# Loading the last stage's first heads, gating rows and low output weights during the stage before it

## The chip, the cores and the metric

The kernel runs on one core of a Trainium2 chip. The metric is the time of one execution in device microseconds. Work is spread over TensorE (PE, matrix products), VectorE (DVE), ScalarE (ACT), GpSimd (POOL) and SyncE (SP, which here only waits and issues DMAs, all through one queue).

## The reference

A gated block of a transformer over 16 sequences of 256 tokens of width 256, with 16 heads of 64:

```python
x = x + tanh(g_xattn) * cross_attention(layernorm(x), ctx, mask)        # 16 heads
y = layernorm(x)
q, k = rope(y @ Wq), rope(y @ Wk)                                       # per head
gv, go = gate(y, Wsel_v), gate(y, Wsel_o)      # sigmoid, the 2 best of 8 experts per head kept
v = einsum('bsd,bhse,hedp->bhsp', y, gv, Wv)                            # value experts
o = softmax(q k^T / 8) v
src2 = einsum('bhsp,bhse,hepd->bsd', o, go, Wo)                         # output experts
src = ln1(y + src2); src = ln2(src + relu(src @ W1 + b1) @ W2 + b2)
x = x + tanh(g_ffn) * src
```

## The kernel before, in words

Every float32 product is made of three float16 products of high and low parts (`product`, line 130). The program has three stages, each a block of its own with a barrier of all engines at its end; results go from stage to stage through scratch tensors in DRAM.

- `phase_cross_attention`: the cross attention of all 16 batches. Beside it the expert weights are split into `b_split`, an SBUF tensor named `expert_weights` of [128, 2, 16, 1312] float16, with a high and a low half of 16 chunks each. Chunk n holds the value experts of head n and a sixteenth of the columns for q, k and the gates.
- `phase_expert_attention`: for each batch (i) eight steps (s), one for a pair of heads; g = 8i + s. In step g TensorE transposes the probabilities of pair g, makes the scores of pair g+1, the expert values of pair g+1 (jobs "v", four products), transposes q and k of pair g+2, does an extra projection of the next batch (jobs "p", "sel", "xT"), and weighs the values of pair g. ScalarE copies the heads of pair g to `headsT`, a buffer of two pairs, at the end of the step (`read_heads`, line 1161). SP stores it every second step (`store_heads`, line 815), and before ScalarE writes pair g (g even) it waits until the store of the two pairs before has landed. `scores(g)` waits until the heads of pair g-1 are read, since it writes their bank. SP's order is written out by hand: in each batch loads of x at s = 0, stores of heads at s = 2, 4, 6 and at the end, at s = 3 the store of a chunk of low output weights (line 843), at the end the store of the gates (line 850). At the stage's end SP waits for all stores.
- `phase_output_ffn`: for each batch 16 steps n, two for a pair of heads (j = n / 2). VectorE multiplies heads by four experts' gating rows into a PSUM bank (`scale`, line 1587), ScalarE casts the product to its high part (line 1690), VectorE subtracts to get the low part (`scaled_low`, line 1594), and TensorE accumulates 24 matmuls (`accumulate`, tile `c_acc`). VectorE's order is scale(n+1), then scaled_low(n), up to four steps ahead of TensorE. The feed forward of the batch before is put in between. After batch 0's steps the weights w1 and w2 are cast and subtracted (`weights`), and batch 1 begins.
- SP's part of the last stage: the gating rows of a pair (1 MiB in two DMAs, each of a row broadcast to 64 partitions, line 1464) go to one of four slots; the rows of pair 4 wait until slot 0 has been read (`gates_of`). The stage starts with the loads of heads, four pairs of gating rows, and the low output weights (4 MiB, line 1481).

In the last stage, `expert_weights` is used again: for w1, w2, `hidden`, `scaled` and the slots of `gates`; heads and the low output weights have tensors of their own. The high output weights (`output_weights`) are made during the second stage.

Of the kernel before, what the change touches and what calls it, by code (L numbers as in the profile page):

```python
# [13 lines left out]
P = 128  # L14
B = 16
# [629 lines left out]
    pass  # L645


def setup(nc, ctx, g_xattn, g_ffn):

    t = Shared()  # L650
    t.ident = ctx.enter_context(nc.sbuf_tensor("ident", [P, P], F32))
    t.minus_half = ctx.enter_context(nc.sbuf_tensor("minus_half", [P, 2], F32))
    t.gates = ctx.enter_context(nc.sbuf_tensor("gates", [P, 3], F32))
    t.settled = ctx.enter_context(nc.semaphore("settled"))
    t.order = ctx.enter_context(nc.sbuf_tensor("order", [P, E], F32))
    with ExitStack() as inner:
        raw = inner.enter_context(nc.sbuf_tensor("gates_raw", [P, 2], F32))
        loaded = inner.enter_context(nc.semaphore("gates_loaded"))
        tanh_done = inner.enter_context(nc.semaphore("tanh_done"))
        zeroed = inner.enter_context(nc.semaphore("zeroed"))  # L660
        block = inner.enter_context(nc.Block())

        @block.sync
        def _(sp):
            sp.dma_start(raw[:, 0:1], g_xattn.partition_broadcast(P)).then_inc(loaded, 16)
            sp.dma_start(raw[:, 1:2], g_ffn.partition_broadcast(P)).then_inc(loaded, 16)

        @block.gpsimd
        def _(pool):
            nc.gpsimd.memset(t.ident[:], 0.0).then_inc(zeroed, 1)  # L670
            nc.gpsimd.memset(t.minus_half[:], -0.5)
            for e in range(E):
# [12 lines left out]


def phase_expert_attention(nc, t, x1_dram, src_dram, headsT_dram, gateT_dram, low_dram, rope, weights, next_source,
                           next_high):


    with ExitStack() as ctx:
# [108 lines left out]
        def _(sp):  # L800
# [17 lines left out]
            def load_next(i):  # L818
                sp.dma_start(raw_next[:], next_source[i, :, :]).then_inc(next_loaded, 16)

            load_x(0)
            load_x(1)
            sp.dma_start(cos_sb[:], rope["cos"]).then_inc(rope_loaded, 16)
# [5 lines left out]
            for i in range(B):  # L829
                store_heads_at = {2: 0, 4: 2, 6: 4}  # L830
                for s in range(PAIRS):
                    if s == 0 and i + 2 < B:
                        sp.wait_ge(src_stored[i % 2], 16 * (i // 2) + 16)
                        settle(sp, t)
                        wait_done(sp, "xT", i, 0, 0)
                        settle(sp, t)
                        load_x(i + 2)
                    if s in store_heads_at:
                        store_heads(PAIRS * i + store_heads_at[s])
                    if s == 3:  # L840
                        sp.wait_ge(next_done, i + 1)
                        settle(sp, t)
                        sp.dma_start(low_dram[i, :, :], next_low[:]).then_inc(low_stored, 16)
                        if i + 1 < B:
                            load_next(i + 1)
                        if i + 2 < B:
                            store_src(i + 2)
                wait_read(sp, "gT", i, 1, 0)
                settle(sp, t)
                sp.dma_start(gateT_dram[i, :, :], gateT[:]).then_inc(gateT_stored, 16)  # L850
                store_heads(PAIRS * i + PAIRS - 2)
# [513 lines left out]
                weigh_values(g)  # L1365


def phase_output_ffn(nc, t, x1_dram, src_dram, headsT_dram, gateT_dram, low_dram, out, w,
                     wo_high, ffn_space):


    with ExitStack() as ctx:
        sb, bank, sem = scope(nc, ctx, "c")
        wo_low = sb("output_low", [P, B, CC], F16)
        wo = [half[:].rearrange("p n (m d) -> p (n m) d", d=D) for half in (wo_high, wo_low)]

        flat = ffn_space[:].rearrange("p k n m -> p (k n m)")
        ffn_w = flat[:, 0:4 * DC * FF].rearrange("p (w k n) -> p w k n", w=2, k=2)
        w1 = ffn_w[:, 0].rearrange("p k (c f) -> p k c f", c=DC)
        w2 = ffn_w[:, 1].rearrange("p k (c d) -> p k c d", c=FC)  # L1380
        EXPERTS, SLOTS, DEEP = E // 2, 4, 4
        raw = sb("raw", [P, 2, DC * FF])
        b1 = sb("b1", [P, FC])
        rows = {k: sb(k, [P, D]) for k in ("ln1_g", "ln1_b", "ln2_g", "ln2_b", "b2")}
        headsT = sb("headsT", [P, PAIRS, S])
        src = sb("src", [P, ST, D])
        x1 = sb("x1", [P, ST, D])
        h1 = sb("h1", [P, ST, D])
# [4 lines left out]
        at = 4 * DC * FF  # L1393
        hidden = flat[:, at:at + 2 * FC * S].rearrange("p (k f s) -> p k f s", k=2, f=FC)
        at += 2 * FC * S
        scaled = flat[:, at:at + DEEP * 2 * EXPERTS * S].rearrange("p (n k e s) -> p n k e s", n=DEEP, k=2, e=EXPERTS)
        at += DEEP * 2 * EXPERTS * S
        gates = flat[:, at:at + 2 * SLOTS * E * S].bitcast(F32).rearrange("p (n e s) -> p n e s", n=SLOTS, e=E)
# [9 lines left out]
        low_loaded = [sem(f"low_loaded{n}") for n in range(4)]  # L1408
        w_split = sem("w_split")
        heads_loaded = [sem("heads_loaded0"), sem("heads_loaded1")]  # L1410
        gates_loaded = [sem(f"gates_loaded{n}") for n in range(SLOTS)]
# [40 lines left out]

        @block.sync
        def _(sp):
            def load_heads(i, half):

                sp.dma_start(headsT[:, 4 * half:4 * half + 4, :], headsT_dram[i, :, 4 * half:4 * half + 4, :])\
                    .then_inc(heads_loaded[half], 16)

            def load_gates(i, j):  # L1460

                rows = gateT_dram[i, :, :].rearrange("(j k e) s -> j k (e s)", k=2, e=E)
                for k in range(2):
                    sp.dma_start(gates[k * DH:(k + 1) * DH, j % SLOTS].rearrange("p e s -> p (e s)"),  # L1464
                                 rows[j, k].partition_broadcast(DH)).then_inc(gates_loaded[j % SLOTS], 16)

            def load_src(i):
                sp.dma_start(src[:], src_dram[i, :, :].rearrange("(t p) d -> p t d", p=P)).then_inc(src_loaded, 16)

# [5 lines left out]
                settle(sp, t)  # L1475
                sp.dma_start(out[i, :, :].rearrange("(t p) d -> p t d", p=P), x1[:]).then_inc(stored, 16)

            load_heads(0, 0)
            for j in range(SLOTS):
                load_gates(0, j)  # L1480
                sp.dma_start(wo_low[:, 4 * j:4 * j + 4, :], low_dram[4 * j:4 * j + 4, :, :].rearrange("n p m -> p n m"))\
                    .then_inc(low_loaded[j], 16)
            load_heads(0, 1)
            load_src(0)
            load_x1(0)
            for n, name in enumerate(("w1", "w2")):
# [7 lines left out]
            def gates_of(i, j):  # L1494

                sp.wait_ge(gated, STEPS * i + PER * (j - SLOTS) + PER)
                settle(sp, t)
                load_gates(i, j)

            def during(i, residual=True, result=True, more=True):  # L1500

# [14 lines left out]
                if more:  # L1516
                    sp.wait_ge(gated, STEPS * i + STEPS // 2)
                    settle(sp, t)
                    load_heads(i + 1, 0)
# [4 lines left out]
                    load_heads(i + 1, 1)  # L1524
                    gates_of(i + 1, SLOTS - 1)

            during(0, False, False)
# [251 lines left out]
def build(nc, x, ctxT, mask, g_xattn, g_ffn, a_wq, a_wk, a_wv, a_wo, b_weights, c_wo, ln1_g, ln1_b,  # L1779
# [6 lines left out]
    with ExitStack() as ctx:  # L1786
        def sb(name, shape, dt=F32):
# [6 lines left out]
        phase_cross_attention(nc, t, x, ctxT, mask, x1_dram, {"wq": a_wq, "wk": a_wk, "wv": a_wv, "wo": a_wo},  # L1794
                              b_weights, b_split)
        c_high = sb("output_weights", [P, B, CC], F16)
        phase_expert_attention(nc, t, x1_dram, src_dram, headsT_dram, gateT_dram, low_dram,
                               {"cos": rope_cos, "sin": rope_sin}, b_split, c_wo, c_high)
        phase_output_ffn(nc, t, x1_dram, src_dram, headsT_dram, gateT_dram, low_dram, out,
                         {"w1": w1, "w2": w2, "b1": b1, "ln1_g": ln1_g, "ln1_b": ln1_b, "ln2_g": ln2_g,  # L1800
                          "ln2_b": ln2_b, "b2": b2}, c_high, b_split)


def rope_tables():
# [49 lines left out]
```

## Time and profile before

| | us |
|---|---|
| median of 3 runs | 3043.28 (3040.71 to 3044.26) |
| the profiled execution, its own time | 3041.05 |
| its span | 3039.3 |
| first stage, about | 0 to 750 |
| second stage, about | 750 to 2106 |
| last stage | 2106.2 to 3039.3 |

Busy over the span: TensorE 94%, VectorE 81%, ScalarE 52%, GpSimd 41%. A timeline row has the start, the time, engine, line, operation, what it writes and reads, and in brackets how long its engine was idle before it and who released it. SPq rows are the issuing of DMAs by SP, not the transfers.

### The profile page before, as it was taken

What the parts mean: (1) busy time and instruction counts of PE and PEld (TensorE: products, weight loads), DVE (VectorE), ACT (ScalarE), POOL (GpSimd) and SP (SyncE); (2) the same over time, 40 slices, a digit from 0 to 9 for tenths busy, and PEclk for the clock granted to TensorE, in tenths of its full rate; (3) what the DMA queues carried; (4) which work ended last, traced back from release to release, by engine and by line L of the source; (5) the groups of instructions that cost most, each with busy time, mean ns of one, the idle gap of its engine ahead of it and who ended that gap; (6) DMA issues with size and microseconds to landing.
All of it is one profiled execution on the core that took longest, in us unless ns stands there. A gap on an engine that the chain in (4) does not pass through costs nothing. (4 is left out here: it accounts for less than half of the span.)

```text
span 3039.3 us, 59817 instructions
## 1 busy us (share of the span) xinstructions
PE 2845.2 (94%) x23360; PEld 1975.3 (65%) x23360; DVE 2449.3 (81%) x4170; ACT 1569.4 (52%) x3741; POOL 1245.5 (41%) x1411
## 2 busy tenths in 40 slices
PE   6999999997899999999999999997799999999997
PEld 4777777775455555555555555554688888888886
DVE  6888888886788888888888888885687888888875
ACT  6777777776344444444444444443244343443433
POOL 2443444343355555555555555554022221222222
PEclk9999999999899999999999999998899999999999
DMA  3111111111000011011011000003988787887881
GB/s 105 38 49 52 40 49 47 50 38 38 25 25 29 30 34 34 25 34 34 31 34 34 31 28 26 27 27 90 257 186 198 173 200 180 190 196 173 201 188 46
DMA packets 94871, 250.20 MB, mean 82 GB/s; under 512 B 10240, under 2 KB 55936, under 8 KB 78208
## 3 DMA queue, kind: packets, MB, share of 16 engines
q1 hardware_dynamic: 94592, 246.39, 32.0%
q8 instruction: 186, 3.05, 0.5%
q14 instruction: 93, 0.76, 0.1%
HBM read 210.70 MB, written 35.65 MB: 81 GB/s over the span
## 5 line engine op out<-in xcount | busy, mean ns | idle before, releaser
L130 PE MATMUL b_shared<-expert_weights,b_srcT 128*128 128x512 f16 (+1 forms) x4032 | 904.9, 376 | 51.8 <-DVE b_mixed L1031 38.4
L130 PEld LDWEIGHTS b_shared<-expert_weights,b_srcT 128*128 128x128 f16 x4032 | 379.1, 98 | 498.1 <-DVE b_mixed L1031 64.4
L130 PE MATMUL c_acc<-output_weights,expert_weights 128*128 128x256 f16 x4096 | 683.4, 274 | 0.0
L130 PE MATMUL c_acc<-c_output_low,expert_weights 128*128 128x256 f16 x2048 | 561.6, 274 | 21.5 <-DVE expert_weights L1594 21.5
L1690 ACT CAST expert_weights<-c_gated 128x1024 f16<-128x1024 f32 x256 | 259.1, 1012 | 538.7 <-DVE c_gated L1587 317.9
L872 POOL TENSOR_TENSOR b_partial<-b_mixed 128x512 f32<-128x512 f32 x256 | 369.3, 1443 | 246.6 <-DVE b_mixed L1031 231.7
L328 POOL TENSOR_SCALAR a_probs<-a_probs,a_inv_sum 128x256 f32<-128x256 f32 x512 | 258.1, 522 | 437.6 <-DVE a_inv_sum L380 437.6
L130 PEld LDWEIGHTS c_acc<-output_weights,expert_weights 128*128 128x128 f16 x4096 | 403.1, 98 | 50.4 <-issue 0.3
L1170 ACT ACTIVATE b_probs<-b_pair,b_neg_max 128x256 f32<-128x256 f32 x512 | 238.7, 474 | 378.0 <-DVE b_neg_max L1038 378.0
L1594 DVE TENSOR_TENSOR expert_weights<-c_gated,expert_weights 128x1024 f16<-128x1024 f32 x256 | 312.2, 1220 | 101.8 <-ACT expert_weights L1690 97.3
L1587 DVE TENSOR_TENSOR c_gated<-expert_weights,c_headsT 128x1024 f32<-128x1024 f32 x256 | 323.0, 1262 | 58.0 <-DMA expert_weights<-gateT_scratch 42.5
L1031 DVE TENSOR_TENSOR b_mixed<-b_shared,b_gate 128x512 f32<-128x512 f32 x512 | 344.0, 681 | 0.8 <-PE b_shared L130 0.8
L476 ACT ACTIVATE a_probs<-a_probs,a_neg_max 128x256 f32<-128x256 f32 x512 | 256.1, 501 | 125.7 <-DVE a_neg_max L372 125.7
L149 DVE SCALAR_TENSOR_TENSOR b_probsT<-b_pair,b_probsT 128x1024 f16<-128x1024 f32 x128 | 156.1, 1220 | 107.7 <-ACT b_probsT L1180 107.4
L130 PEld LDWEIGHTS c_acc<-c_output_low,expert_weights 128*128 128x128 f16 x2048 | 201.5, 98 | 47.6 <-DVE expert_weights L1594 23.5
L372 DVE CUSTOM_DVE_ANT_0 a_probs<-a_score,a_mask 128x256 f32<-128x256 f32 x512 | 194.2, 417 | 18.5 <-PE a_score L140 18.5
L888 POOL TENSOR_TENSOR b_v<-b_partial,b_v 128x256 f16<-128x256 f32 x128 | 97.0, 758 | 256.6 <-ACT b_v L1188 256.6
L1570 POOL TENSOR_TENSOR expert_weights<-c_relu,expert_weights 128x512 f16<-128x512 f32 x64 | 101.1, 1580 | 198.2 <-ACT expert_weights L1710 198.2
L878 POOL TENSOR_TENSOR b_partial<-b_partial 128x512 f32<-128x512 f32 x128 | 177.3, 1385 | 10.0
L1180 ACT CAST b_probsT<-b_pair 128x1024 f16<-128x1024 f32 x128 | 129.5, 1012 | 84.2 <-PE b_pair L1310 84.2
L1148 ACT ACTIVATE b_qk<-b_shared 128x512 f32<-128x512 f32 x128 | 76.5, 597 | 186.1 <-PE b_shared L130 186.1
L149 DVE SCALAR_TENSOR_TENSOR b_qkT<-b_shared,b_qkT 128x512 f16<-128x512 f32 x128 | 88.3, 690 | 98.3 <-ACT b_qkT L1136 98.3
(135 smaller groups left out, 4776.1 us busy)
## 6 DMA issues: line engine op xcount, KB each, us to landing
expert_weights<-gateT_scratch SPq DMA_DIRECT2D x256, 512.0 KB, 11.6
headsT_scratch<-b_headsT SPq DMA_DIRECT2D x64, 256.0 KB, 2.4
c_headsT<-headsT_scratch SPq DMA_DIRECT2D x32, 512.0 KB, 11.5
a_raw_next<-in_b_weights SPq DMA_DIRECT2D x16, 656.0 KB, 4.1
b_raw_next<-in_c_wo SPq DMA_DIRECT2D x16, 512.0 KB, 4.2
a_x_in<-in_x SPq DMA_DIRECT2D x16, 256.0 KB, 4.4
a_ctx_raw<-in_ctxT SPq DMA_DIRECT2D x16, 256.0 KB, 4.6
a_mask<-in_mask SPq DMA_DIRECT2D x16, 256.0 KB, 2.7
```

What stands on the lines that cost most here:

```text
L130: mm = nc.tensor.matmul(out, lhs(a), rhs(b), start=(first and n == 0), stop=(last and n == len(PASSES) - 1))
L149: return nc.vector.scalar_tensor_tensor(out=dst, in0=src, scalar=scale, in1=high, op0=ALU.mult, op1=ALU.subtract)
L328: step = nc.gpsimd.tensor_scalar(probs[:, g % 2, k, qt, :], probs[:, g % 2, k, qt, :], inv_sum[:, g % 2, k * ST + qt:k * ST + qt + 1], 1.0 ...
L372: step = nc.vector.tensor_tensor_reduce(out=probs[:, g % 2, k, qt, :], in0=score[k][:, qt * S:(qt + 1) * S], in1=mask_sb[:, i % 2, qt, :], ...
L476: step = nc.scalar.activation(probs[:, g % 2, k, qt, :], probs[:, g % 2, k, qt, :], ACT.Exp, bias=neg_max[:, g % 2, k, qt:qt + 1], scale=-1.0,
L872: nc.gpsimd.tensor_tensor(partial[:, k], mixed[:, k, :, 0:4, :], mixed[:, k, :, 4:8, :], ALU.add)\
L878: nc.gpsimd.tensor_tensor(summed[:, :, 0:2, :], summed[:, :, 0:2, :], summed[:, :, 2:4, :], ALU.add)\
L1031: nc.vector.tensor_tensor(mixed[:, k, st], shared[b][:].rearrange("p (e d) -> p e d", e=E), gv[:, st, h, :].unsqueeze(2).broadcast_to([P, ...
L1170: step = nc.scalar.activation(probs[:, g % 2, k, qt, :], pair_ps[g % 2][:, lo:lo + S], ACT.Exp, bias=neg_max[:, g % 2, 2 * k + qt:2 * k + ...
L1587: nc.vector.tensor_tensor(gated_heads[n % 2][:].rearrange("p (e s) -> p e s", e=EXPERTS), gates[:, j % SLOTS, half * EXPERTS:(half + 1) * ...
L1594: nc.vector.tensor_tensor(scaled[:, n % DEEP, LO].rearrange("p e s -> p (e s)"), gated_heads[n % 2][:], scaled[:, n % DEEP, HI].rearrange( ...
L1690: nc.scalar.copy(scaled[:, n % DEEP, HI].rearrange("p e s -> p (e s)"), gated_heads[n % 2][:])\
```

## The change

The new class `OutputSpace` lays heads, four slots of gating rows and the low output weights over `expert_weights` itself: heads (8 KiB per partition, chunks 0 to 3) and gating rows (the next 32 KiB, chunks 3 to 15) over the high half, low output weights (32 KiB, chunks 0 to 12) over the low half. It is made before the second stage and holds the loading functions and their semaphores. In the last batch of the second stage SP calls `prefetch(s)` in each step; it waits until the projection of q and k (s = 0) or the values of the pair s+1 (s = 1 to 6) are done, so that heads 0 to 2s+3 are no longer read, and loads into their chunks. The last stage starts without these loads; w1, w2, `hidden` and `scaled` get tensors of their own.

```diff
+class OutputSpace:
+    GROUPS, SLOTS = 4, 4
+    def __init__(self, nc, ctx, space, headsT_dram, gateT_dram, low_dram):
+        flat = [space[:, k].rearrange("p n m -> p (n m)") for k in (HI, LO)]
+        size = PAIRS * S * 2
+        self.headsT = flat[HI][:, 0:size].bitcast(F32).rearrange("p (j s) -> p j s", j=PAIRS)
+        self.gates = flat[HI][:, size:size + 2 * self.SLOTS * E * S].bitcast(F32)\
+            .rearrange("p (n e s) -> p n e s", n=self.SLOTS, e=E)
+        self.wo_low = flat[LO][:, 0:B * CC].rearrange("p (n m) -> p n m", m=CC)
...
+    def load_heads(self, sp, i, half):
...
+    def load_gates(self, sp, i, j):
...
+    def load_low(self, sp, n):
+        m = B // self.GROUPS
+        sp.dma_start(self.wo_low[:, m * n:m * n + m, :],
+                     self.low_dram[m * n:m * n + m, :, :].rearrange("n p m -> p n m")).then_inc(self.low_loaded[n], 16)
@@ phase_expert_attention, block.sync
+            def prefetch(s):
+                if s == 0:
+                    wait_done(sp, "p", B - 1, 3, 1)
+                    settle(sp, t)
+                elif s < PAIRS - 1:
+                    wait_done(sp, "v", PAIRS * (B - 1) + s + 1, 1, 1)
+                    settle(sp, t)
+                if s == 0:
+                    space.load_heads(sp, 0, 0)
+                    space.load_heads(sp, 0, 1)
+                    space.load_low(sp, 0)
+                if s == 2:
+                    space.load_gates(sp, 0, 0)
+                    space.load_low(sp, 1)
+                if s == 3:
+                    space.load_gates(sp, 0, 1)
+                    space.load_low(sp, 2)
+                if s == 5:
+                    space.load_gates(sp, 0, 2)
+                    sp.wait_ge(low_stored, 16 * B)
+                    settle(sp, t)
+                    space.load_low(sp, 3)
+                if s == 6:
+                    space.load_gates(sp, 0, 3)
...
+                    if i == B - 1:
+                        prefetch(s)
@@ phase_output_ffn
-        wo_low = sb("output_low", [P, B, CC], F16)
-        headsT = sb("headsT", [P, PAIRS, S])
+        ffn_w = sb("ffn_w", [P, 2, 2, DC * FF], F16)
+        hidden = sb("hidden", [P, 2, FC, S], F16)
+        scaled = sb("scaled", [P, DEEP, 2, EXPERTS, S], F16)
...
-            load_heads(0, 0)
-            for j in range(SLOTS):
-                load_gates(0, j)
-                sp.dma_start(wo_low[:, 4 * j:4 * j + 4, :], low_dram[4 * j:4 * j + 4, :, :].rearrange("n p m -> p n m"))\
-                    .then_inc(low_loaded[j], 16)
-            load_heads(0, 1)
             load_src(0)
             load_x1(0)
```

## Rows read from the trace of the kernel before

**Rows 1.** Busy time by stretches: us, then PE, PEld, DVE, ACT, POOL, clock, DMA

```profile
2103.00:2119.00 16.00, 0.00 (x0) 0.00 (x0) 3.54 (x3) 2.33 (x3) 0.52 (x1) 0.50 0.79 213
2119.00:2163.00 44.00, 24.00 (x173) 18.67 (x174) 17.23 (x15) 7.08 (x7) 1.84 (x2) 0.77 1.03 282
...
2220.00:2277.00 57.00, 55.93 (x512) 49.83 (x510) 48.35 (x54) 24.99 (x34) 13.84 (x11) 1.00 0.77 174
```

**Rows 2.** Waits in 2103 to 2165: total us, times, longest

```profile
DVE c_gated L1587 <- DMA expert_weights<-gateT_scratch: 41.4, 5, 16.3
```

**Rows 3.** Order of time on SP, the last stage: start, us of issue

```profile
2106.23 0.32 SPq L1457 DMA_DIRECT2D c_headsT<-headsT_scratch  x1
...
2126.51 1.18 SPq L1468 DMA_DIRECT2D c_src<-src_scratch  x1
...
2146.79 6.61 SPq L1464 DMA_DIRECT2D expert_weights<-gateT_scratch  x8
...
2251.34 0.38 SPq L1468 DMA_DIRECT2D c_src<-src_scratch  x1
...
2960.00 0.38 SPq L1468 DMA_DIRECT2D c_src<-src_scratch  x1
```

**Rows 4.** Order of time on VectorE, GpSimd and TensorE, batch 0 of the last stage

```profile
2115.43 2.37 DVE L1587 TENSOR_TENSOR c_gated<-expert_weights,c_headsT 128x1024 f32<-128x1024 f32 x2 [14.71 <-DMA expert_weights<-gateT_scratch]
...
2138.85 1.23 DVE L1587 TENSOR_TENSOR c_gated<-expert_weights,c_headsT 128x1024 f32<-128x1024 f32 x1 [3.09 <-DMA expert_weights<-gateT_scratch]
...
2159.90 1.23 DVE L1587 TENSOR_TENSOR c_gated<-expert_weights,c_headsT 128x1024 f32<-128x1024 f32 x1 [16.29 <-DMA expert_weights<-gateT_scratch]
...
2176.87 1.23 DVE L1587 TENSOR_TENSOR c_gated<-expert_weights,c_headsT 128x1024 f32<-128x1024 f32 x1
...
2182.65 4.48 DVE L149 SCALAR_TENSOR_TENSOR expert_weights<-c_raw,expert_weights 128x2048 f16<-128x2048 f32 x2
...
2155.57 0.93 POOL L1554 TENSOR_SCALAR c_ln_g<-c_ln_g,gates 128x256 f32<-128x256 f32 x1 [48.81 <-DMA c_b<-in_b]
...
2119.02 0.61 PE L1731 MATMUL c_acc<-c_zeros 128*128 128x512 f16 x1 [16.14 <-DVE expert_weights L1594]
...
2133.43 0.28 PE L130 MATMUL c_acc<-c_output_low,expert_weights 128*128 128x256 f16 x1 [2.43 <-DVE expert_weights L1594]
...
2189.51 0.38 PE L1731 MATMUL c_acc<-c_zeros 128*128 128x512 f16 x1 [0.52 <-issue]
```

**Rows 5.** The chain that ended last, in order of time: start, us

```profile
2215.32 2.62 PE c_acc L130 x24
```

**Rows 6.** Short stretches of TensorE alone: us, busy (matmuls), clock, DMA share, GB/s

```profile
2119.00:2122.00 3.00, 2.98 (x14) 0.50 0.97 208
...
2134.00:2137.00 3.00, 3.00 (x18) 0.53 1.03 221
2137.00:2140.00 3.00, 3.00 (x26) 0.90 0.98 290
```

**Rows 7.** DMA issues: count, KB each, median us from issue to landing

```profile
headsT_scratch<-b_headsT SPq DMA_DIRECT2D x64, 256.0 KB, 2.4
...
b_src<-x_scratch SPq DMA_DIRECT2D x16, 256.0 KB, 3.1
...
c_x<-x_scratch SPq DMA_DIRECT2D x16, 256.0 KB, 6.4
```

**Rows 8.** Order of time in the second stage's last batch

```profile
2068.73 2.75 PE L130 MATMUL b_shared<-expert_weights,b_srcT 128*128 128x512 f16 x12
...
2080.64 0.37 ACT L1161 COPY b_headsT<-b_pair 128x256 f32<-128x256 f32 x1 [1.18 <-PE b_pair L1322]
...
2081.50 0.83 PE L1297 MATMUL b_pair<-b_qkT 64*128 64x256 f16 x12
...
2085.29 2.75 PE L130 MATMUL b_shared<-expert_weights,b_srcT 128*128 128x512 f16 x12
...
2097.73 1.01 ACT L1180 CAST b_probsT<-b_pair 128x1024 f16<-128x1024 f32 x1 [0.59 <-PE b_pair L1310]
```

More of the change, by code:

```diff
@@ L645 @@
     pass
+class OutputSpace:
[7 more added lines that the diff above has]
+        self.wo_low = flat[LO][:, 0:B * CC].rearrange("p (n m) -> p n m", m=CC)
+        self.headsT_dram, self.gateT_dram, self.low_dram = headsT_dram, gateT_dram, low_dram
+        self.heads_loaded = [ctx.enter_context(nc.semaphore(f"heads_loaded{n}")) for n in range(2)]
+        self.gates_loaded = [ctx.enter_context(nc.semaphore(f"gates_loaded{n}")) for n in range(self.SLOTS)]
+        self.low_loaded = [ctx.enter_context(nc.semaphore(f"low_loaded{n}")) for n in range(self.GROUPS)]
+    def load_heads(self, sp, i, half):
+        sp.dma_start(self.headsT[:, 4 * half:4 * half + 4, :], self.headsT_dram[i, :, 4 * half:4 * half + 4, :])\
+            .then_inc(self.heads_loaded[half], 16)
+    def load_gates(self, sp, i, j):
+        rows = self.gateT_dram[i, :, :].rearrange("(j k e) s -> j k (e s)", k=2, e=E)
+        for k in range(2):
+            sp.dma_start(self.gates[k * DH:(k + 1) * DH, j % self.SLOTS].rearrange("p e s -> p (e s)"),
+                         rows[j, k].partition_broadcast(DH)).then_inc(self.gates_loaded[j % self.SLOTS], 16)
+    def load_low(self, sp, n):
+        m = B // self.GROUPS
+        sp.dma_start(self.wo_low[:, m * n:m * n + m, :],
+                     self.low_dram[m * n:m * n + m, :, :].rearrange("n p m -> p n m")).then_inc(self.low_loaded[n], 16)
 def setup(nc, ctx, g_xattn, g_ffn):
@@ L687, in phase_expert_attention @@
 def phase_expert_attention(nc, t, x1_dram, src_dram, headsT_dram, gateT_dram, low_dram, rope, weights, next_source,
-                           next_high):
+                           next_high, space):
     with ExitStack() as ctx:
@@ L1365, in _, with phase_output_ffn @@
                 weigh_values(g)
-def phase_output_ffn(nc, t, x1_dram, src_dram, headsT_dram, gateT_dram, low_dram, out, w,
-                     wo_high, ffn_space):
+def phase_output_ffn(nc, t, x1_dram, src_dram, out, w, wo_high, space):
     with ExitStack() as ctx:
         sb, bank, sem = scope(nc, ctx, "c")
-        wo_low = sb("output_low", [P, B, CC], F16)
-        wo = [half[:].rearrange("p n (m d) -> p (n m) d", d=D) for half in (wo_high, wo_low)]
-        flat = ffn_space[:].rearrange("p k n m -> p (k n m)")
-        ffn_w = flat[:, 0:4 * DC * FF].rearrange("p (w k n) -> p w k n", w=2, k=2)
+        wo = [half.rearrange("p n (m d) -> p (n m) d", d=D) for half in (wo_high[:], space.wo_low)]
+        headsT, gates = space.headsT, space.gates
+        heads_loaded, gates_loaded, low_loaded = space.heads_loaded, space.gates_loaded, space.low_loaded
+        ffn_w = sb("ffn_w", [P, 2, 2, DC * FF], F16)
         w1 = ffn_w[:, 0].rearrange("p k (c f) -> p k c f", c=DC)
         w2 = ffn_w[:, 1].rearrange("p k (c d) -> p k c d", c=FC)
-        EXPERTS, SLOTS, DEEP = E // 2, 4, 4
+        EXPERTS, SLOTS, DEEP = E // 2, space.SLOTS, 4
         raw = sb("raw", [P, 2, DC * FF])
@@ L1407, in phase_output_ffn @@
         ffn_loaded, w_high = sem("ffn_loaded"), sem("w_high")
-        low_loaded = [sem(f"low_loaded{n}") for n in range(4)]
         w_split = sem("w_split")
-        heads_loaded = [sem("heads_loaded0"), sem("heads_loaded1")]
-        gates_loaded = [sem(f"gates_loaded{n}") for n in range(SLOTS)]
         src_loaded, x1_loaded = sem("src_loaded"), sem("x1_loaded")
@@ L1454, in _ @@
         def _(sp):
[L1455 to L1465, printed above, removed]
             def load_src(i):
@@ L1497, in gates_of @@
                 settle(sp, t)
-                load_gates(i, j)
+                space.load_gates(sp, i, j)
             def during(i, residual=True, result=True, more=True):
@@ L1518, in during @@
                     settle(sp, t)
-                    load_heads(i + 1, 0)
+                    space.load_heads(sp, i + 1, 0)
                     for j in range(SLOTS - 1):
@@ L1523, in during @@
                     settle(sp, t)
-                    load_heads(i + 1, 1)
+                    space.load_heads(sp, i + 1, 1)
                     gates_of(i + 1, SLOTS - 1)
@@ L1796, in build @@
         c_high = sb("output_weights", [P, B, CC], F16)
+        space = OutputSpace(nc, ctx, b_split, headsT_dram, gateT_dram, low_dram)
         phase_expert_attention(nc, t, x1_dram, src_dram, headsT_dram, gateT_dram, low_dram,
-                               {"cos": rope_cos, "sin": rope_sin}, b_split, c_wo, c_high)
-        phase_output_ffn(nc, t, x1_dram, src_dram, headsT_dram, gateT_dram, low_dram, out,
+                               {"cos": rope_cos, "sin": rope_sin}, b_split, c_wo, c_high, space)
+        phase_output_ffn(nc, t, x1_dram, src_dram, out,
                          {"w1": w1, "w2": w2, "b1": b1, "ln1_g": ln1_g, "ln1_b": ln1_b, "ln2_g": ln2_g,
-                          "ln2_b": ln2_b, "b2": b2}, c_high, b_split)
+                          "ln2_b": ln2_b, "b2": b2}, c_high, space)
 def rope_tables():
```

6 lines of the change are left out of this document (removed).

## The prediction

> **What bounds the kernel now.** I read the view of busy time by stretches first. TensorE is busy nearly all the time inside the stages, but not at the start of the last one: of the 16 us from 2103 it has none, of the 44 us from 2119 only 24.00, and from 2220 on it has 55.93 of 57 [rows 1]. In the two poor stretches the DMA engines stand at a share of 0.79 and 1.03, in the good one at 0.77. Then the waits: in 2103 to 2165 VectorE waited 41.4 us, in five pieces, for gating rows [rows 2]. The order of time shows the same. The first instruction of the last stage is a load at 2106.23 (T0 from here on) [rows 3]. VectorE's first multiplication starts at 2115.43, TensorE at 2119.02 after 16.14 us of idling. VectorE's step 6 starts at 2138.85, but step 8 only at 2159.90, because its gating rows are queued behind low weights, heads, src, x1, w1, w2 and the row vectors [rows 4]. TensorE reaches batch 1 at 2189.51, 83.28 us after T0 [rows 4]. From there on it is the bound: the chain shows its steps of 24 matmuls at 2.62 us each [rows 5], and the src loads of batches 2 and 15, at 2251.34 and 2960.00, are 54.51 us apart per batch [rows 3]. So batch 0 of the last stage is bound by the load queue and everything behind it is shifted rigidly by what batch 0 takes.
>
> **The change, in the last stage.** Gone from the queue after T0 are heads (1 MiB), gating rows of pairs 0 to 3 (4 MiB) and low weights (4 MiB). What is left for TensorE is:
> - Fill. From VectorE's first multiplication to TensorE's first matmul it was 2119.02 - 2115.43 = 3.59 us [rows 4], two multiplications, a cast beside them and one subtraction. VectorE now has its data at T0, so TensorE starts at T0 + 3.6.
> - Step 0 runs cold. The granted clock was 0.50 in 2119 to 2122 after the gap, the lower of its two levels (1.2 of 2.4 GHz) [rows 6], and the array idles about 7 us here. 25 matmuls at twice 0.109 us (2.62/24) are 5.3 us. The other 15 steps take 15 x 2.62 = 39.3 us. VectorE makes a step in (2176.87 - 2159.90)/7 = 2.42 us [rows 4], less than 2.62, so it isn't late.
> - Together: TensorE begins batch 1 at T0 + 3.6 + 5.3 + 39.3 = T0 + 48.2, against T0 + 83.3: **35.1 us less**.
>
> This holds if the loads that remain keep up. Between step 6's rows and the last row vector (POOL starts at 2155.57) the queue moved 4.64 MiB (low weights 1, heads 0.5, src and x1 0.5, w1 and w2 2, vectors 0.64) in 16.7 us, 3.6 us per MiB [rows 4]; gating rows alone need 2159.90 - 2155.57 = 4.3 us for 1 MiB. I take 4.7, as heads and rows of pair 0, 1.5 MiB, took 9.2 us from T0 (3.1 us until data moves, 1.4 for heads, 4.7 for gates). In front of pair 4's rows there are now src, x1, w1, w2 and five vectors, 3.14 MiB: they end at T0 + 3.1 + 11.3 = 14.4, pair 4 lands at T0 + 19.1, pairs 5 to 7 at 23.8, 28.5, 33.2, then half the next heads (1.4) and the next pair 0 at 39.3. VectorE queues step 7's subtraction behind step 8's multiplication; TensorE wants step 7 at T0 + 8.9 + 6 x 2.62 = 24.6, so pair 4 must be there by 24.6 - 2.45 = 22.2. Slack is 3.1 us, and grows, as two steps take 5.24 us and a pair's rows 4.7. The next pair 0 goes to VectorE at 39.3: two instructions (2.45), both weight subtractions (4.48 [rows 4]), two more (2.45) give 48.7, half a microsecond after TensorE is ready. I book -35.0.
>
> **The change, in the second stage.** Fourteen loads of 0.5 or 1 MiB, 9 MiB in all, and eight waits go into SP's queue of batch 15. Their issue costs nothing by itself (0.32 us for the load of T0 [rows 3], on an SP that mostly waits in this stage). Loads of the burst of step 0 end by about 2057, before anything is wanted. Behind SP's new waits stand the stores of head pairs, for which ScalarE waits before it overwrites the store's buffer two steps later, and TensorE's scores and ScalarE's casts stand behind that copy. A store landed 2.4 us after issue in an empty queue, but a c_x load of equal size takes 6.4 us behind 1 MiB of gating rows, where the like b_src load takes 3.1 [rows 7]. I read this as one queue served in order. Two bursts of 2 MiB (gating rows and low weights; a pair of them took (2138.85 - 2115.43)/3 = 7.8 us [rows 4]) meet a store:
> - Step 3's burst is released when the values of step 124 are done, 2068.73 + 2.75 = 2071.5 [rows 8], with the previous burst (from 2063.2) and the last low store still moving until 2073.4 to 2074.8 (first data 1.7 to 3.1 us after issue, the one from the store's 2.4 less its transfer). It ends at 2081.3 to 2082.7 and the store of pairs 2 and 3, issued behind it, lands at 2082.0 to 2083.3. The copy that waits ran at 2080.64, and TensorE's scores behind it at 2081.50 [rows 8]: with 0.4 us for the copy, 0.9 to 2.3 us late.
> - Step 5's burst is released at 2085.29 + 2.75 = 2088.0; its store lands 10.2 to 11.6 us later, 2098.3 to 2099.7, and after the copy the cast of 2097.73 [rows 8] starts 1.0 to 2.4 us late. The normalised gates and the last product hang on it.
> - Step 6's 1 MiB ends before the last stores are issued: nothing.
>
> That is 1.9 to 4.7 us, TensorE being full in these steps, and each stall can drop its clock: after the gap of 2.43 us before 2133.43 [rows 4] the grant was 0.53 in 2134 to 2137 [rows 6], worth up to 1.7 us once. Bounds are therefore 0 (the store overtakes) and 6.4; nothing here can gain, since no step of TensorE waits for a load in this batch. I take 4.0, nearer the in-order row. By the Trainium skill, DMA: Bandwidth & Descriptors (section Queues, rings and completion order), SP's DMAs use one ring per DMA engine and descriptors are taken up in ring order, which speaks against putting stores behind big loads; by that rule the second stage loses the 1.9 to 4.7 us above. The same section adds that a later DMA may complete before an earlier one; the c_x row, 3.3 us above its like, agrees with waiting in line.
>
> The engines aren't booked as slowed by the loads: at a DMA share of 0.77 TensorE still was busy 55.93 of 57 us at the full clock [rows 1].
>
> **Sum.** -35.0 + 4.0 = -31.0 us. The profiled execution took 3041.05 us for a span of 3039.3, 2.2 us under the median; the change is the same shift for both, so the median 3043.28 becomes 3012.3.
>
> **Rivals.**
> - *Stores aren't held up.* If stores interleave with loads the 4.0 goes, and if the clock comes back earlier than in the old cold start up to 2.5 more: 3008.3, at best 3005.8. For it: nothing but the possibility that a small DMA overtakes. Against: the c_x row.
> - *Batch 0 stays bound by loads.* If all remaining loads move at the gating rows' 4.7 us per MiB, pair 4 lands at T0 + 22.6 (0.4 late), the next pair 0 at 43.8 to 44, and batch 1 starts at 53.2: 5 us of the gain go, 3017.3. If SP issues src to the last vector as slowly as before, 2146.79 - 2126.51 = 20.3 us [rows 3], pair 4 lands at 28.1 and the next pair 0 at 49.3; batch 1 starts at 58.6, 10.4 us late: 3022.7. Against it: those issues stood behind 6.5 MiB in a full queue, which is empty now.
> - *The change only moves the wait.* Were the last batch of the second stage to give back nearly all (every burst and store serialised with the steps, 7.8 us times four bursts, 31 us), the time would be 3040 to 3045. Against: loads pass beside computing in all later batches.
> - *Slower: the clock stays down.* The stall near 2081.5 puts TensorE at 1.2 GHz; if the grant stayed at 0.50 through the rest of batch 15 (some 20 us of TensorE work) and batch 0 of the last stage (39.3), that costs 59 us, against 31 gained: 3071. It decides once the low clock covers over 31 us of work. Against: it came back after each gap, by 2140 after the one of 2133.43, with 0.90 in 2137 to 2140 [rows 6].
>
> **How the numbers follow.** Forecast as worked out, 3009 to 3016: 0.56. Stores not held up: 0.17. Loads still bind: 0.21. Wait only moved: 0.03. Slower: 0.03. The range 3005.0 to 3024.0 takes in the first three, with the bounds 0 and 6.4 of the stores and 10.4 of the loads, and leaves out the last two and the tails of the rest. Within 0.2% is what a measurement of this kernel can't tell from no change: 3037.2 to 3049.4. So faster 0.94, same 0.03, slower 0.03.
>
> **What would show it.** In the profile after: TensorE's first c_acc matmul 3.6 us behind the stage's first load, 48 us to batch 1, waits of VectorE for gating rows below 4 us. In batch 15, ScalarE's copies of heads for steps 124 and 126 waiting for a headsT store, the stage's end 2 to 6 us later than before against its batch start, and stores landing after 9 us instead of 2.4. The forecast fails if pair 4's rows land past T0 + 22, if those stores land in 2 to 3 us, or if batches 2 to 15 change their 54.5 us.

## The result and the profile after

The changed kernel took 3013.74 us (median of 4, 3011.68 to 3015.79) against 3043.33 us before: the ratio is 0.9908, with a 95% interval of 0.9893 to 0.9922. In us that is 28.0 (23.7 to 32.6) by the ratio and 29.6 by the medians. The profiled execution has a span of 3009.9 us, against 3039.3, 29.4 less.

The stretches of [rows 1], after, from the view of busy time by stretches:

```profile
2103.00:2119.00 16.00, 7.25 (x38) 4.68 (x39) 10.13 (x11) 4.86 (x8) 1.19 (x2) 0.50 0.57 180
2119.00:2163.00 44.00, 42.39 (x387) 37.63 (x386) 39.72 (x33) 18.68 (x17) 2.28 (x2) 1.00 1.03 234
```

TensorE is busy 42.39 us of the 44 where it was 24.00, and the DMA engines are as full as before (1.03). The waits in 2103 to 2165, which answer to [rows 2]:

```profile
DVE c_gated L1624 <- DMA expert_weights<-gateT_scratch: 3.5, 2, 2.8
```

41.4 us of waiting for gating rows became 3.5. The order of time on all engines, which answers to [rows 3, 4, 8]:

```profile
2062.65 0.37 ACT L1226 COPY b_headsT<-b_pair 128x256 f32<-128x256 f32 x1 [1.17 <-PE b_pair L1387]
...
2070.15 1.09 SPq L674 DMA_DIRECT2D expert_weights<-gateT_scratch  x2
2071.29 0.58 SPq L680 DMA_DIRECT2D expert_weights<-output_low_scratch  x1
2071.99 0.43 SPq L852 DMA_DIRECT2D headsT_scratch<-b_headsT  x1
...
2082.11 0.37 ACT L1226 COPY b_headsT<-b_pair 128x256 f32<-128x256 f32 x1 [4.07 <-DMA headsT_scratch<-b_headsT]
...
2082.62 0.83 PE L1362 MATMUL b_pair<-b_qkT 64*128 64x256 f16 x12 [2.48 <-ACT b_headsT L1226]
...
2101.41 0.37 ACT L1226 COPY b_headsT<-b_pair 128x256 f32<-128x256 f32 x1 [4.73 <-DMA headsT_scratch<-b_headsT]
...
2110.16 0.37 SPq L1511 DMA_DIRECT2D c_src<-src_scratch  x1
...
2113.87 0.61 PE L1768 MATMUL c_acc<-c_zeros 128*128 128x512 f16 x1 [7.02 <-DVE c_scaled L1631]
...
2126.68 1.38 POOL L1591 TENSOR_SCALAR c_ln_g<-c_ln_g,gates 128x256 f32<-128x256 f32 x1 [15.99 <-DMA c_b<-in_b]
...
2131.22 1.23 DVE L1624 TENSOR_TENSOR c_gated<-expert_weights 128x1024 f32<-128x1024 f32 x1 [2.83 <-DMA expert_weights<-gateT_scratch]
...
2151.24 1.23 DVE L1624 TENSOR_TENSOR c_gated<-expert_weights 128x1024 f32<-128x1024 f32 x1 [0.69 <-DMA expert_weights<-gateT_scratch]
...
2160.37 0.38 PE L1768 MATMUL c_acc<-c_zeros 128*128 128x512 f16 x1 [1.61 <-issue]
```

Two marks cut this stretch into parts that can be compared from one execution to the next: the start A of ScalarE's copy of heads in step 122 of the second stage, before any store is late, and the start C of batch 1 of the last stage. Between them lies T0, the last stage's first load. Before, A is the row

```profile
2064.07 0.37 ACT L1161 COPY b_headsT<-b_pair 128x256 f32<-128x256 f32 x1 [1.18 <-PE b_pair L1322]
```

so A to T0 took 2106.23 - 2064.07 = 42.16 us, and now takes 2110.16 - 2062.65 = 47.51: **5.35 us lost**. T0 to C took 83.28 and now takes 2160.37 - 2110.16 = 50.21: **33.07 us won**. The rest of the stage is 849.5 us against 849.8 (848.9 to 851.0 over the profiles of all runs below). This execution also reached A 1.42 us earlier than the one before, which isn't the change. 33.07 - 5.35 + 0.3 + 1.42 = 29.4, the whole difference of the spans.

### The profile page after: what moved, and what is told of

The parts are those of the page before. It is cut to its first block and busy times, and to the rows that moved or that the text cites. A ratio compares the mean times of both kernels' runs of the same rounds, so it can differ in the third digit from the quotient of the medians.

```text
span 3009.9 us, 59825 instructions
## 1 busy us (share of the span) xinstructions
PE 2838.4 (94%) x23360; PEld 1972.7 (66%) x23360; DVE 2446.3 (81%) x4170; ACT 1568.8 (52%) x3741; POOL 1249.8 (42%) x1411
## 5 line engine op out<-in xcount | busy, mean ns | idle before, releaser
L130 PE MATMUL c_acc<-output_weights,c_scaled 128*128 128x256 f16 x4096 | 678.9, 273 | 0.0
L130 PE MATMUL c_acc<-expert_weights,c_scaled 128*128 128x256 f16 x2048 | 559.4, 273 | 1.5 <-DVE c_scaled L1631 1.5
L1727 ACT CAST c_scaled<-c_gated 128x1024 f16<-128x1024 f32 x256 | 259.1, 1012 | 504.5 <-DVE c_gated L1624 286.5
L130 PEld LDWEIGHTS c_acc<-output_weights,c_scaled 128*128 128x128 f16 x4096 | 401.6, 98 | 49.1 <-issue 0.3
L1631 DVE TENSOR_TENSOR c_scaled<-c_gated,c_scaled 128x1024 f16<-128x1024 f32 x256 | 312.3, 1220 | 102.0 <-ACT c_scaled L1727 97.5
L1624 DVE TENSOR_TENSOR c_gated<-expert_weights 128x1024 f32<-128x1024 f32 x256 | 321.9, 1258 | 24.9 <-PEq L728 5.6
L130 PEld LDWEIGHTS c_acc<-expert_weights,c_scaled 128*128 128x128 f16 x2048 | 200.8, 98 | 25.7 <-DVE c_scaled L1631 2.3
L1607 POOL TENSOR_TENSOR c_hidden<-c_relu,c_hidden 128x512 f16<-128x512 f32 x64 | 101.1, 1579 | 193.0 <-ACT c_hidden L1747 193.0
## 6 DMA issues: line engine op xcount, KB each, us to landing
expert_weights<-gateT_scratch SPq DMA_DIRECT2D x256, 512.0 KB, 11.8
```

Source lines behind the costliest of these rows:

```text
L130: mm = nc.tensor.matmul(out, lhs(a), rhs(b), start=(first and n == 0), stop=(last and n == len(PASSES) - 1))
L1624: nc.vector.tensor_tensor(gated_heads[n % 2][:].rearrange("p (e s) -> p e s", e=EXPERTS), gates[:, j % SLOTS, half * EXPERTS:(half + 1) * ...
L1631: nc.vector.tensor_tensor(scaled[:, n % DEEP, LO].rearrange("p e s -> p (e s)"), gated_heads[n % 2][:], scaled[:, n % DEEP, HI].rearrange( ...
L1727: nc.scalar.copy(scaled[:, n % DEEP, HI].rearrange("p e s -> p (e s)"), gated_heads[n % 2][:])\
```

## The experiments

For each run the time is given, and where the argument needs them A to T0 and T0 to C of its profile. C is read from batch 1's first matmul, the c_zeros row; except in the better version it comes 7.90 or 7.91 us before the src load of batch 1. All ratios are to the kernel before on the same chip.

**Layout only.** Nothing is loaded ahead; the loads stand at the start of the last stage as before, into the new places.

```diff
-                    if i == B - 1:
-                        prefetch(s)
...
+            space.load_heads(sp, 0, 0)
+            for j in range(SLOTS):
+                space.load_gates(sp, 0, j)
+                space.load_low(sp, j)
+            space.load_heads(sp, 0, 1)
             load_src(0)
```

> The new layout with no load moved: heads, gating rows and low weights are loaded at the start of the last stage in the old order. My theory (the whole gain is batch 0's loads): 3043.3 within 0.2%, TensorE reaches batch 1 at 83.3 us after the stage's first load, and the second stage's last batch has no wait for a store. Rival (part of the gain is from tiles of their own for the products' parts and w1, w2, away from the tensor that DMAs write): below 3037, with TensorE's or VectorE's steps of the last stage shorter than 2.62 and 2.42 us.

Measured: 3042.88 us, ratio 1.000 (0.999 to 1.001). A to T0 is 42.15, and batch 1 starts 85.69 us after T0. The new layout is worth nothing by itself; the gain is the loads'. T0 to C is 2.4 us longer than in the profile of before, with the same loads in the same order. As the times of the two kernels agree, I take this as the spread of this stretch from one execution to another; repeated profiles of the kernel before would be needed to show it.

**Half of the move.** Low weights not loaded ahead but in front of src and x1:

```diff
-                    space.load_low(sp, 0)
...
+            for j in range(SLOTS):
+                space.load_low(sp, j)
             load_src(0)
```

> The changed kernel, with the low output weights (4 MiB) not loaded ahead but at the start of the last stage, in front of src and x1; heads and gating rows still ahead. The second stage's bursts are 1 MiB then, a store behind one lands after 5 to 6 us, in time: the last stage starts 42.2 to 43 us after the copy of step 122, 5 us less than in the changed kernel. Batch 0: TensorE's first matmul waits for a quarter of the low weights (T0 + 3.1 + 2.9), and pair 4's rows come 11 to 12.5 us later than now, at T0 + 32 to 34, where they were wanted by 22.2: batch 1 begins at 60 to 63 us instead of 50.2. Time 3013.7 - 5 + 11.5 = 3020, within 2 us. Rival (moving the gating rows is all that counts, since VectorE waited for them alone): 3009.

Measured: 3016.78 us, ratio 0.9907 (0.989 to 0.9923). A to T0 is 42.13, so bursts of 1 MiB hold up no copy, though the two stores behind them landed 7.5 and 6.6 us after issue and not 5 to 6. VectorE waits for pair 4:

```profile
2106.60 2.38 SPq L680 DMA_DIRECT2D expert_weights<-output_low_scratch  x4
...
2135.50 1.23 DVE L1620 TENSOR_TENSOR c_gated<-expert_weights 128x1024 f32<-128x1024 f32 x1 [10.03 <-DMA expert_weights<-gateT_scratch]
```

These rows come 28.9 us after T0, not the 32 to 34 that I expected, and C is at 59.4, not 60 to 63: 4 MiB of low weights delay them by 7.8 us, 2 us per MiB, and the time is 3 us under what I had said. The rival, 3009, is out by more than 7 us. The same for the gating rows, by the same edit (`load_gates` in place of `load_low`):

> The changed kernel, with the four pairs' gating rows (4 MiB) loaded at the start of the last stage instead of ahead; heads and low weights still ahead. The bursts ahead of stores are 1 MiB of low weights: no copy of heads waits, the last stage starts 42.2 us after the copy of step 122, as without the change. VectorE starts when pair 0's rows are there, about 7 us after the stage's start, and TensorE 3.6 us behind it. Gating rows take 4.7 us per MiB, so pair 4's come 18.8 us later than the 21.1 us of the changed kernel, at T0 + 40: batch 1 begins at 67 to 69 us. Together with the run that left the low weights late (59.4 us), the two halves of the move should add up to the whole: 83.3 - 50.2 = 33.1 against (83.3 - 68) + (83.3 - 59.4) = 39, less the 6 us that one of them alone would leave hidden behind TensorE. Time 3013.7 - 5.4 + 18 = 3026, within 2.

Measured: 3026.46 us, ratio 0.9941 (0.9922 to 0.996); A to T0 42.13, T0 to C 68.8, as expected. TensorE's first matmul comes at T0 + 11.2 and pair 4's rows at T0 + 38.1, where I had 40: 17.0 us later than in the changed kernel, 4.3 per MiB and not 4.7. That only gating rows count is out: everything ahead of them in the queue counts. Gating rows count more (18.6 us against 9.2) for the same bytes. Each half of the move alone saves 14.5 and 23.9 us of T0 to C, 38.4 together against 33.1 for the whole, near the 39 I had worked out.

**Two MiB more after T0.** w1 and w2 loaded a second time:

```diff
+            for n, name in enumerate(("w1", "w2")):
+                source = w[name].rearrange("(c p) e -> p c e", p=P)
+                sp.dma_start(again[:, n].rearrange("p (c e) -> p c e", c=source.shape[1]), source)\
+                    .then_inc(ffn_loaded, 16)
...
```

> The changed kernel, with w1 and w2 loaded a second time into a tensor of their own that nothing reads, 2 MiB more behind the first. If batch 0 has no slack left against its loads, the rows of pair 4 and of batch 1's pair 0 land 5.4 to 7.2 us later (2.7 to 3.6 us per MiB), TensorE begins batch 1 at 55 to 59 us instead of 50.2, and the time is 3019 to 3021. If there are 3 us of slack, as I had worked out, it is 3016 to 3018. If TensorE bounds batch 0, 3013.7.

Measured: 3020.61 us, ratio 0.9922 (0.9905 to 0.9938).

```profile
2110.44 0.37 SPq L1512 DMA_DIRECT2D c_src<-src_scratch  x1
...
2132.81 0.93 POOL L1596 TENSOR_SCALAR c_ln_g<-c_ln_g,gates 128x256 f32<-128x256 f32 x1 [21.84 <-DMA c_b<-in_b]
...
2137.38 1.23 DVE L1629 TENSOR_TENSOR c_gated<-expert_weights 128x1024 f32<-128x1024 f32 x1 [8.72 <-DMA expert_weights<-gateT_scratch]
```

C is at T0 + 56.7, 6.5 us later than in the changed kernel (4.1 later than in its second profile, below), and the time is up by 6.9 by the medians and 4.3 by the ratios: most or all of the added transfer, so batch 0 has no 3 us of slack against its loads. The last row vector is in at T0 + 22.4 where it was at 2126.68 - 2110.16 = 16.5, so these 2 MiB of large loads took 5.9 us, 2.9 per MiB. That isn't a fixed price: the 4 MiB of low weights in front cost 2.0 per MiB above.

**Pair 4 first.** Same bytes, another order:

```diff
             load_src(0)
             load_x1(0)
...
+            gates_of(0, SLOTS)
+            load_w(0)
+            gates_of(0, SLOTS + 1)
+            load_w(1)
...
```

> The changed kernel, with the gating rows of pair 4 issued before w1 and those of pair 5 before w2 in the last stage. Together the queue moves the same bytes before the rows of batch 1's pair 0. My theory: VectorE's wait of 2.83 us before step 8 goes, but the rows of batch 1's pair 0 still land 41 us after the stage's start, the w1 and w2 subtractions stand behind them, and TensorE begins batch 1 at 50 us as before: 3013.7, no change that can be told. Rival (pair 4 being late is what costs the 2 us that batch 0 takes longer than I worked out): batch 1 begins at 48.2 us and the time is 3011.7.

Measured: 3013.06 us, ratio 0.9902 (0.9885 to 0.9918). T0 to C is 49.87.

```profile
2112.39 0.37 SPq L1511 DMA_DIRECT2D c_src<-src_scratch  x1
...
2153.13 1.23 DVE L1631 TENSOR_TENSOR c_gated<-expert_weights 128x1024 f32<-128x1024 f32 x1 [2.44 <-DMA expert_weights<-gateT_scratch]
```

VectorE's wait before step 8 is gone and the rows of batch 1's pair 0 still come at T0 + 40.7 (41.1 in the changed kernel). So what binds is the sum of the loads before those rows, and pair 4 was just in time.

**Stores first.** The bursts of steps 3 and 5 are issued in steps 4 and 6, behind the store:

```diff
                 if s == 3:
+                    pass
+                if s == 4:
                     space.load_gates(sp, 0, 1)
                     space.load_low(sp, 2)
-                if s == 5:
+                if s == 6:
                     space.load_gates(sp, 0, 2)
...
                     space.load_low(sp, 3)
-                if s == 6:
                     space.load_gates(sp, 0, 3)
```

> The changed kernel, but the loads of steps 3 and 5 of the last batch are issued in steps 4 and 6, behind the store of heads that stood behind them. My theory (stores wait in line behind 2 MiB of loads; this costs the second stage 5.35 us): each headsT store lands in 2.3 to 2.6 us again, ScalarE's two waits for a store (4.07 and 4.73 us) go, the last stage starts 5.35 us earlier after the same step of the last batch, and the time is 3013.7 - 5.4 = 3008.3 us (2 us of doubt for the later gating rows of pairs 2 and 3). Rival (the loads slow the stage by themselves, through the memory or the engines' ports, wherever they stand): the stage is as long as in the changed kernel, 3013.7.

Measured: 3015.17 us, ratio 0.9908 (0.9892 to 0.9925), and A to T0 48.4, worse than 47.5. Neither theory had this. No copy of heads waits any more, but in this edit both bursts still stood behind the wait for the values of their step (issued at 2077.83 and 2093.96), so 3 MiB were ahead of the last two stores, and SP waits for those before the barrier. The DMA issues in 2093 to 2112 of this run:

```profile
headsT_scratch<-b_headsT SPq DMA_DIRECT2D x1, 256.0 KB, 8.6
...
gateT_scratch<-b_gateT SPq DMA_DIRECT2D x1, 128.0 KB, 9.4
```

The wait had moved from the copies to the stage's end. So the run showed where the stall can go, but its time doesn't decide between the theories; the next one does.

**Stores between the bursts.** Each burst right behind its store, without waiting for the values of its own step (those of the step before are enough for its chunks):

```diff
             def prefetch(s):
+                if s == 4:
+                    space.load_gates(sp, 0, 1)
+                    space.load_low(sp, 2)
+                if s == 6:
+                    space.load_gates(sp, 0, 2)
+                    sp.wait_ge(low_stored, 16 * B)
+                    settle(sp, t)
+                    space.load_low(sp, 3)
                 if s == 0:
...
-                if s == 3:
-                    space.load_gates(sp, 0, 1)
-                    space.load_low(sp, 2)
-                if s == 5:
...
```

> As the first experiment, but the two bursts are issued right behind the store of their step (4 and 6) and no longer wait for the values of the pair after it; only the rows of pair 3 do. So each burst has a whole step before the next store, and the stage's last store has at most the rows of pair 3 ahead of it. Theory (a store pays for whatever load is queued ahead of it): no copy of heads waits for a store, and the last stage starts 42.2 to 42.8 us after the copy of heads of step 122 ends its wait, where it was 42.16 before and 47.51 in the changed kernel; with batch 0 as it is (50 to 53 us, as the loads go) the time is 3008 to 3010. Rival (the 9 MiB need so much of the DMA engines in the last batch that some store is always late): 45 us or more, 3012 or more.

Measured: 3009.94 us, ratio 0.9885 (0.9868 to 0.9902). A to T0 is 43.19, T0 to C 49.93.

```profile
2064.14 0.37 ACT L1226 COPY b_headsT<-b_pair 128x256 f32<-128x256 f32 x1 [1.17 <-PE b_pair L1387]
...
2072.84 0.32 SPq L852 DMA_DIRECT2D headsT_scratch<-b_headsT  x1
2073.21 1.10 SPq L674 DMA_DIRECT2D expert_weights<-gateT_scratch  x2
...
2080.71 0.37 ACT L1226 COPY b_headsT<-b_pair 128x256 f32<-128x256 f32 x1 [1.17 <-PE b_pair L1387]
...
2096.84 0.37 ACT L1226 COPY b_headsT<-b_pair 128x256 f32<-128x256 f32 x1 [1.21 <-PE b_pair L1387]
...
2107.33 0.37 SPq L1511 DMA_DIRECT2D c_src<-src_scratch  x1
```

Both copies wait for TensorE alone, 1.17 and 1.21 us, and 4.3 of the 5.35 us are back with the same 9 MiB loaded in the same batch. It isn't the loads beside computing that cost, it is a store with 2 MiB in front of it. The last microsecond goes with the last store, which lands 3.4 us after issue, behind pair 3's rows, where it took 2.4 before; I had left 0.6 for it.

**Stores on another queue.** The loads as in the changed kernel, the four stores of the last batch issued by ScalarE:

```diff
+            def store_heads(g):
+                act.wait_ge(heads_read, g + 3)
+                settle(act, t)
+                act.dma_start(headsT_dram[g // PAIRS, :, g % PAIRS:g % PAIRS + 2, :], headsT[:])\
+                    .then_inc(headsT_stored, 16)
...
                 turned_high_part(g)
+                if i == B - 1 and s in (2, 4, 6):
+                    store_heads(g - 2)
...
```

> The changed kernel, with the four stores of heads of the last batch issued by ScalarE on its own queue instead of by SP; all loads stay where they are. If the delay is one of order within SP's queue, the store shares the DMA engines with the burst but doesn't wait for its end: it lands in 3 to 6 us instead of about 9.5, the copies of heads don't wait, and 4 to 5 us come back (3009), less up to 1 us for ScalarE's issuing. If the delay is the DMA engines being full, whoever issues, the store takes 8 us or more here too and the time stays at 3013.7 or above.

Measured: 3013.43 us, ratio 0.9901 (0.9885 to 0.9918). A to T0 is 45.30. In 2062 to 2085 the DMA issues of the changed kernel have the first of these lines, those of this one the last; the line above it is ScalarE's queue in that window (packets, MB, share of the DMA engines):

```profile
headsT_scratch<-b_headsT SPq DMA_DIRECT2D x1, 256.0 KB, 10.1
```

```profile
q10 hardware_dynamic: 144, 0.26, 3.1%
...
headsT_scratch<-b_headsT ACTq DMA_DIRECT2D x1, 256.0 KB, 9.0
```

A queue of its own made the store 1.1 us faster, not 4 to 7. The gap in TensorE shrank from 2.48 to 1.33 us and the stage got 2.2 of the 5.35 us back. So order within SP's queue is a part only; most of the delay is there whoever issues, while the burst fills the DMA engines. The packets show where it sits: ScalarE issued the store at 2072.77, SP's queue had the engines to itself at a share of 0.99 until 2077.0, and only then did packets of ScalarE's queue begin to move. The later store did the same: issued at 2090.74, no packet before 2096.0, landed after 9.2 us against 10.3. The Trainium skill states in DMA: Bandwidth & Descriptors (section Issuing engines are not separate DMA queues) that DMAs of different engines run on the same 16 DMA engines, and that issuing from several saves issue time only. The 9.0 us agree with it. Why the store's packets start more than 4 us after issue though it is alone in its queue, no run here tells.

**The better version.** Stores between the bursts, and w1 (1 MiB) issued behind the second stage's last store, into the free end of the low half:

```diff
+        self.w1_raw = flat[LO][:, B * CC:B * CC + 2 * DC * FF].bitcast(F32)
...
                 store_heads(PAIRS * i + PAIRS - 2)
+            sp.dma_start(space.w1_raw.rearrange("p (c e) -> p c e", c=DC), w1.rearrange("(c p) e -> p c e", p=P))\
+                .then_inc(space.w1_loaded, 16)
...
```

> The same, and w1 (1 MiB) is loaded into the part of the low half that the low weights leave free, issued behind the second stage's last store, ahead of the barrier. Theory (batch 0 of the last stage is still held up by the loads after its start, above all by the rows of batch 1's pair 0): those rows land 3 to 4 us earlier after the stage's start, VectorE's waits for gating rows shrink to under 1 us in all, TensorE begins batch 1 at 48.2 to 49 us after the stage's start instead of 50.2 to 53.8, and the time is 3006 to 3007, below both kernels and the other experiments. Rival (TensorE's own work and the cold clock bound batch 0): no better than without it.

Measured: 3007.01 us, ratio 0.9875 (0.9858 to 0.9891); A to T0 43.33, T0 to C 48.76. It was then run again beside the changed kernel on one chip:

> The kernel with stores between the bursts and w1 early, beside the changed kernel on one chip. By the two segments of their profiles (second stage from the copy of step 122: 43.3 against 47.5 us; batch 0: 48.3 against 50.2) it is 6.1 us faster than the changed kernel, 3007 to 3008 against 3013 to 3015.

> The changed kernel itself, to set beside the last one and to see how much its own segments vary: second stage 47.5 us from the copy of step 122, which has been the same to 0.1 us in three profiles of kernels with this order of loads; batch 0 of the last stage 50 to 53 us, as fast as the loads go in that execution. 3013 to 3015.

Measured: 3007.09 us, ratio 0.9885 (0.9869 to 0.9901), for the better version, with A to T0 43.40 and T0 to C 48.71; 3014.63 us, ratio 0.9902 (0.9887 to 0.9918), for the changed kernel, with 47.45 and 52.6. The intervals of the two ratios overlap; what tells them apart are the parts of the profiles, 4.2 and 4.1 us in the second stage, 1.4 and 3.9 in batch 0, and the medians on this chip, 7.5 us apart. The rows of the better version, second profile:

```profile
2063.74 0.37 ACT L1230 COPY b_headsT<-b_pair 128x256 f32<-128x256 f32 x1 [1.17 <-PE b_pair L1391]
...
2107.14 0.37 SPq L1516 DMA_DIRECT2D c_src<-src_scratch  x1
...
2110.84 0.61 PE L1774 MATMUL c_acc<-c_zeros 128*128 128x512 f16 x1 [8.27 <-DVE c_scaled L1636]
...
2155.85 0.38 PE L1774 MATMUL c_acc<-c_zeros 128*128 128x512 f16 x1
```

Here TensorE bounds batch 0: from its first matmul to C it has no gap, and the row of C shows none before it, where the changed kernel's has 1.61 us. Both profiles give 48.7 to 48.8 us, half a microsecond more than the prediction's fill, cold step and 15 steps add up to. What w1 early is worth by itself is less sure: 1.2 us of T0 to C and 2.9 of the median against the run without it, whose times (3004.68 to 3013.74) overlap with these. In the five profiles with all of w1 and w2 loaded once after T0 and the rest ahead it was 49.9, 49.9, 50.2, 52.6, 53.0 and, with the stores on ScalarE's queue, 53.8, as the loads went.

## Why the prediction came out, and where its terms were off

3012.3 us was forecast and 3013.74 measured; the sum of -31.0 stands against -28.0 by the ratio and -29.6 by the medians. The sum is of two terms that were both off, in the same direction: by the profiles' parts they are -33.1 and +5.35, together -27.7. That the medians came within 1.4 us is in part luck, as the parts miss by 3.3.

- **What bounded batch 0: shown.** Gating rows in a full load queue. With the layout alone the time stays (ratio 1.000); each half of the move takes back its share.
- **Fill, cold step and pace: as forecast within 0.5 us.** T0 to TensorE's first matmul took 3.7 us against 3.6, the clock was at 0.50 for the first step, and where loads aren't late (the better version) the whole is 48.7 to 48.8 against 48.2: the fill took 0.1 us more and the 16 steps 45.0 us instead of 44.6.
- **Loads after T0: 2 us too early.** The step that missed is "3.14 MiB: they end at T0 + 3.1 + 11.3 = 14.4": they ended at T0 + 16.5. I took the mean of 3.6 us per MiB from a stretch of 4.64 MiB with 4 MiB of large loads in it. By the 2.9 per MiB of the doubled w1 and w2, 2.5 MiB of large loads would take 7.3 of the 16.5 - 3.1 = 13.4 us and leave about 6 for the five row vectors and b1, 0.64 MiB. That split is an estimate: without w1 the last row vector is in at T0 + 12.3 to 12.8, so that 1 MiB cost 3.7 to 4.2 us, and low weights cost 2.0 per MiB. What is shown is that this mix of loads took 2.1 us more than a mean over another mix gave. All that follows shifted: pair 4 at 21.1 instead of 19.1, batch 1's pair 0 at 41.1 instead of 39.3, batch 1 at 50.2 instead of 48.2 to 48.7. The slack of 3.1 us that I gave pair 4 was 1.1. So this term was -33.1 and not -35.0, 0.5 us of it TensorE's own, and the second rival (loads still bind) was true for 1.5 us in this profile and 3.9 in the other one of the same kernel.
- **Stores behind bursts: the right mechanism, 5.35 us instead of 4.0.** Both stores were late, at the places named. Step 3's store landed 10.1 us after issue and TensorE stood 2.48 us; step 5's cost 2.8. From a burst's first issue to the landing of the store behind it were 12.0 and 12.1 us (2070.15 and 2089.28 to ScalarE's start), and I had 10.5 to 11.8 and 10.2 to 11.6. The share of up to 1.7 us that I added for the clock wasn't there; without it the forecast was 1.9 to 4.7, under what was measured.
- **How a store waits: half missed.** I read the c_x row of [rows 7] as one queue served in order, and priced the rival as a gain of the whole 4.0 if stores could go past. Moving the stores to another queue gave back 2.2 of 5.35 us. Most of the delay stays on a queue of its own while the burst fills the DMA engines; what cured it is when the burst is issued, not from where.
- **The rest of the stage: rigid**, 849.5 us against 849.8. The rivals of a wait only moved and of a clock that stays down didn't happen.

## What to carry to other kernels

When loads move into an earlier stage's tail, list what that stage still has to store, and put each burst right behind a store, with time to end before the next one: the same bytes cost 5.35 us in one order and 1.0 in the other, and 6.2 where the bursts stood behind a store but were issued late. Price a queue's backlog by kinds of transfers (here broadcast gating rows took 4.2 to 4.7 us per MiB, large loads 2.0 to 4.2), not by a mean over a mix, and leave room for what stays uncertain. And after a queue at the start of a stage is relieved, look at the loads that are still in it: here, with 1 MiB more moved ahead, batch 0 was 1.2 to 3.9 us shorter.

## What the runs showed of the hardware that was not expected

- A second DMA queue hardly helps a small store beside 2 MiB of loads: 9.0 and 9.2 us to landing against 10.1 and 10.3, and 2.4 with no load beside it [rows 7]. The store's packets began to move more than 4 us after issue.
- The granted clock didn't fall after TensorE's gap of 2.48 us in the second stage, where it had after one of 2.43 before [rows 4, 6]. In the changed kernel the stretches of 3 us from 2079 are

```profile
2079.00:2082.00 3.00, 1.14 (x12) 1.00 0.43 154
2082.00:2085.00 3.00, 2.38 (x20) 1.00 0.00 0
2085.00:2088.00 3.00, 3.00 (x18) 1.00 0.00 0
```

  TensorE had been busy without a gap for the 39 us from 2040 before this one, and before the other only for 12, with a gap of 1.15 in between and after 16 us of idling; which of the two matters wasn't tried.
- The same loads in the same order differ by 2.4 us from one execution to another (83.3 and 85.7; 50.2 and 52.6), while A to T0 repeats to 0.1 us: 42.13 to 42.16 in four profiles where no store is late, and 47.45 to 47.52 in four where two stores wait behind the bursts. So not every wait for DMAs spreads like this; why the one after T0 does, no run tells.
